# Last attention of an eight-layer kernel: key mask by a minimum on VectorE in place of mask products on TensorE

**Trace summary.** How to read it: one execution, slowest core, us unless ns; L and a number is a source line. 1 busy time by engine, 2 the same in 40 slices (tenths; PEclk the granted TensorE clock), 3 DMA queues, 4 the chain that set the end, 5 groups by cost and what they waited for, 6 DMA issues and landing times. The chain is left out here.

```text
span 1349.5 us, 15075 instructions; the slowest of 8 cores (1331.0 to 1349.5 us)
## 1 busy us (share of the span) xinstructions
PE 1019.5 (76%) x4857; PEld 499.5 (37%) x4857; DVE 824.2 (61%) x2076; ACT 493.9 (37%) x716; POOL 305.2 (23%) x208
## 2 busy tenths in 40 slices
PE   4956377776766766879637999699945999955987
PEld 2222123223444433536302332466731334332336
DVE  4799898997666725635645893421244669545524
ACT  3735133332301433243302667433331246631343
POOL 0069498983003414300400000000010000020000
PEclk9668789998658878888856999699975579975558
DMA  2244356663200000010460000000044001001000
GB/s 76 101 156 156 109 187 202 190 200 117 85 0 34 1 1 0 1 45 1 166 148 16 26 13 2 9 0 1 1 169 103 1 11 28 2 1 48 1 1 4
DMA packets 27730, 81.44 MB, mean 60 GB/s; under 512 B 5813, under 2 KB 12597, under 8 KB 26885
## 3 DMA queue, kind: packets, MB, share of 16 engines
q1 hardware_dynamic: 27557, 80.34, 19.1%
q10 hardware_dynamic: 96, 0.15, 0.0%
HBM read 74.58 MB, written 3.93 MB: 58 GB/s over the span
## 5 line engine op out<-in xcount | busy, mean ns | idle before, releaser
L662 DVE TENSOR_TENSOR_SCAN scratch<-psum,scratch 128x1024 f32<-128x1024 f32 x64 | 144.7, 2279 | 2.6 <-POOL scratch L583 1.7
L1408 ACT ACTIVATE scratch<-psum 128x1024 f32<-128x1024 f32 (+1 forms) x96 | 88.5, 953 | 128.8 <-PE psum L1365 80.6
L528 ACT ACTIVATE psum<-weights,small 128x1024 f32<-128x1024 f32 x64 | 71.5, 1118 | 160.7 <-DVE scratch L662 160.7
L2324 DVE SCALAR_TENSOR_TENSOR x_stream<-psum,expert_weights,x_stream 128x128 f32<-128x128 f32 x192 | 54.0, 344 | 99.5 <-PE psum L2236 87.9
L405 PE MATMUL psum<-products,constants 128*128 128x512 f32 x176 | 96.5, 679 | 19.0 <-DVE products L670 19.0
L2236 PEld LDWEIGHTS psum<-weights,scratch 128*128 128x128 f32 x832 | 102.7, 197 | 20.4 <-issue 14.2
L2236 PE MATMUL psum<-weights,scratch 128*128 128x128 f32 x832 | 106.7, 283 | 1.4 <-DVE expert_weights L2157 0.5
L1434 DVE TENSOR_REDUCE small<-psum 128x1 f32<-128x512 f32 x128 | 84.9, 686 | 25.3 <-PE psum L1344 24.2
L1344 PE MATMUL psum<-weights 72*128 72x512 bf16 (+3 forms) x192 | 68.6, 415 | 30.5 <-PEq L68 26.5
L1440 DVE CUSTOM_DVE_ANT_0 scratch<-psum,scratch,small 128x512 bf16<-128x512 f32 (+3 forms) x128 | 67.3, 545 | 38.5 <-PE psum L1344 37.5
L2281 ACT ACTIVATE scratch<-psum,weights 128x512 f32<-128x512 f32 x80 | 55.0, 687 | 88.9 <-PE psum L2221 88.9
(11 more groups left out here) (381 smaller groups left out, 1872.6 us busy)
## 6 DMA issues: line engine op xcount, KB each, us to landing
normed<-bc_rows SPq DMA_DIRECT2D x43, 512.0 KB, 4.8
normed_again<-bc_rows SPq DMA_DIRECT2D x31, 512.0 KB, 4.8
normed_t<-bc_rows SPq DMA_DIRECT2D x10, 512.0 KB, 6.3
weights<-in_retention SPq DMA_DIRECT2D x1, 5066.5 KB, 15.4
weights<-in_wide_experts SPq DMA_DIRECT2D x1, 4193.0 KB, 14.0
weights<-in_gated_layer SPq DMA_DIRECT2D x1, 3868.5 KB, 12.1
weights<-k_parts SPq DMA_DIRECT2D x24, 96.0 KB
weights<-q_parts SPq DMA_DIRECT2D x24, 96.0 KB
```

The costliest lines, as they stand in the source:

```text
L528: nc.scalar.activation(decay[m % 2], delta[b][:, k, :], ACT.Exp, scale=neg_a[:, k, n:n + 1]).then_inc(s_dec, 1)
L662: nc.vector.tensor_tensor_scan(state[:, m % DEPTH, :], decay[m % 2], inp[:, m % DEPTH, :], 0.0, ALU.mult, ALU.add).then_inc(s_st, 1)
L1408: nc.scalar.activation(room_of(n, t)[:, 2 * pair:2 * pair + 2, 0:w], c.psum[:, first:first + 2, 0:w], ACT.Exp, scale=SCORE_SCALE).then_inc ...
```

**Starting point.**

| what | value |
|---|---|
| time, 3 runs | median 1356.92 us (1346.69 to 1369.65) |
| the profiled execution: its time, its span | 1351.21 us, 1349.5 us |
| spans of the 8 cores | 1331.0 to 1349.5 us |
| mean granted TensorE clock, by core | 0.794 to 0.810 |
| PE, DVE, ACT, POOL busy, whole span | 76%, 61%, 37%, 23% |
| the attention stage here, first row product to last step | about 1243 to 1312 us of the span |
| busy in 1266 to 1274 us: PE, DVE, ACT | 8.00, 3.55, 3.03 us of 8.00 |
| busy in 1274 to 1282 us: PE, DVE, ACT | 8.00, 5.54, 1.79 us of 8.00 |
| busy in 1298 to 1306 us: PE, DVE, ACT | 7.61, 0.00, 3.59 us of 8.00 |
| granted clock in each of these | 0.50 |

**Task.**

```python
q = rmsnorm(apply_rope((h @ Wq + bq).reshape(batch, seq, NQ, HD), cos, sin), qn_w)
k = rmsnorm(apply_rope((h @ Wk + bk).reshape(batch, seq, NKV, HD), cos, sin), kn_w)
...
k = jnp.repeat(k, rep, axis=2); v = jnp.repeat(v, rep, axis=2)
scores = jnp.einsum('bthd,bshd->bhts', q, k) / np.sqrt(HD)
causal = jnp.tril(jnp.ones((seq, seq), dtype=bool))
scores = jnp.where(causal[None, None], scores, -jnp.inf)
attn = jax.nn.softmax(scores, axis=-1)
out = jnp.einsum('bhts,bshd->bthd', attn, v)
```

**Change tried.** The two mask products of each key step are left out. Behind the exponential VectorE takes the minimum of the first 32 queries of each head with a table: 3e38 where the key may be seen, 0 where not. The value products wait for that. In the order of work the minimum of step j stands at 1.4 steps behind its key step and the value products at 1.7, where they stood at 1.5; a step is 1.2 row units. The bf16 copy of the mask that was made at the start goes, and the constants grow by the new table.

```diff
@@ own_order
-        items += [(keys + pace * (j + 1.5), "values", (g, j)) for j in range(NTB)]
-        items += [(keys + pace * (NTB + 0.6), "copy", (g,)), (keys + pace * (NTB + 1.7), "finish", (g,))]
+        items += [(keys + pace * (j + 1.4), "keep", (g, j)) for j in range(NTB)]
+        items += [(keys + pace * (j + 1.7), "values", (g, j)) for j in range(NTB)]
+        items += [(keys + pace * (NTB + 0.8), "copy", (g,)), (keys + pace * (NTB + 1.7), "finish", (g,))]
...
@@ own_attention_stage, TensorE, key
                 for x, bank in enumerate(banks):
-                    nc.tensor.matmul(bank[:, :, 0:w_], keys[0:ROWS, g, j * P:(j + 1) * P], queries[0:ROWS, g, 2 * x:2 * x + 2, OWN - w_:OWN],
+                    ins = nc.tensor.matmul(bank[:, :, 0:w_], keys[0:ROWS, g, j * P:(j + 1) * P], queries[0:ROWS, g, 2 * x:2 * x + 2, OWN - w_:OWN],
                                      start=True, stop=True)
-                for x, bank in enumerate(banks):
-                    ins = nc.tensor.matmul(bank[:, :, 0:OWN_ROWS], mask_bf[:, 0:P], c.ident_bf[:, 0:OWN_ROWS].unsqueeze(1).to_broadcast([P, 2, OWN_ROWS]),
-                                           start=False, stop=True, skip_group_check=True)
                 ins.then_inc(s_ks, 1)
 
             def values(g, j):
                 n, w_ = NTB * g + j, width(j)
-                pe.wait_ge(s_exp, n + 1)
+                pe.wait_ge(s_kept, n + 1)
@@ own_attention_stage, VectorE
+            def keep(g, j):
+                n = NTB * g + j
+                part = weights[n % 3][:, :, 0:OWN_ROWS]
+                dve.wait_ge(s_exp, n + 1)
+                nc.vector.tensor_tensor(part, part, kept.unsqueeze(1).to_broadcast([P, HG, OWN_ROWS]), ALU.min).then_inc(s_kept, 1)
+
...
-            run({"rows": rows, "maxima": maxima, "turn": turn, "finish": finish})
+            run({"rows": rows, "maxima": maxima, "turn": turn, "keep": keep, "finish": finish})
...
@@ start
-            nc.vector.tensor_copy(c.own_mask_bf, c.own["mask"]).then_inc(s_ready, 1)
@@ host_layout
+        ("kept", np.where(at[:, None] <= np.arange(OWN_ROWS)[None, :] * SHARE + share, MOST, 0.0)),
@@
-MASKED = -1e30
+MASKED, MOST = -1e30, 3e38
```

More of the change, by code:

```diff
@@ L1638, in own_order, with own_attention_stage @@
         items += [(keys + pace * j, "key", (g, j)) for j in range(NTB)]
-        items += [(keys + pace * (j + 1.5), "values", (g, j)) for j in range(NTB)]
-        items += [(keys + pace * (NTB + 0.6), "copy", (g,)), (keys + pace * (NTB + 1.7), "finish", (g,))]
+        items += [(keys + pace * (j + 1.4), "keep", (g, j)) for j in range(NTB)]
+        items += [(keys + pace * (j + 1.7), "values", (g, j)) for j in range(NTB)]
+        items += [(keys + pace * (NTB + 0.8), "copy", (g,)), (keys + pace * (NTB + 1.7), "finish", (g,))]
     return [(what, at) for _, what, at in sorted(items, key=lambda x: x[0])]
-def own_attention_stage(c, name, q_buf, k_buf, v_all, tiles, weights, sums_t, small_bf, junk, mask, mask_bf):
+def own_attention_stage(c, name, q_buf, k_buf, v_all, tiles, weights, sums_t, small_bf, junk, mask, kept):
     nc = c.nc
@@ L1661, in own_attention_stage @@
     keys = k_buf.rearrange("p (g t) -> p g t", g=NGROUPS)
-    names = "row_scores max_ready key_scores exp_ready values_added sums_copied sums_turned normalised maxima_split maxima_turned maxima_copied rows_set_even rows_set_odd dve"
+    names = "row_scores max_ready key_scores exp_ready values_added sums_copied sums_turned normalised maxima_split maxima_turned maxima_copied rows_set_even rows_set_odd kept dve"
     order = own_order()
     with c.stage(name, names) as (block, sems):
-        s_rs, s_max, s_ks, s_exp, s_pv, s_half, s_turn, s_norm, s_split, s_mt, s_mc, *s_rows, s_dve = sems
+        s_rs, s_max, s_ks, s_exp, s_pv, s_half, s_turn, s_norm, s_split, s_mt, s_mc, *s_rows, s_kept, s_dve = sems
         width = lambda j: OWN - j * OWN_ROWS
@@ L2442, in build @@
     c.own = {n: own_pack[:, o:o + k] for n, (o, _, k) in own_at["at"].items()}
-    c.own_mask_bf = nc.alloc_sbuf_tensor("own_mask_bf16", [P, OWN_SPAN], BF16)[:, :]
     c.loaded, c.loads = [nc.alloc_semaphore(f"operands_loaded_{n}") for n in range(2 * BUFS)], [0] * (2 * BUFS)
@@ L2631, in run_sublayers @@
     weights = [cv.take(HG, OWN) for _ in range(3)]
-    own_attention_stage(c, "a7", q_buf, k_buf, v_all, tiles, weights, [cv.take(OWN) for _ in range(2)], bf(4 * P), junk, c.own["mask"], c.own_mask_bf)
+    own_attention_stage(c, "a7", q_buf, k_buf, v_all, tiles, weights, [cv.take(OWN) for _ in range(2)], bf(4 * P), junk, c.own["mask"], c.own["kept"])
     output_stage(c, "a7out", tiles, own_t, w["wo"], a_own, gate=(w["wg"], w["bg"]), bias=w["bo"])
```

**Outcome.** Change in run time: +0.88%.

| | before | after |
|---|---|---|
| median of 22 runs each | 1357.45 us | 1368.57 us |
| ratio, with its 95% interval | | 1.0088 (1.0059 to 1.0116) |
| span of the profiled core | 1349.5 us (core 6) | 1357.5 us (core 3) |
| spans of the 8 cores | 1331.0 to 1349.5 us | 1339.6 to 1357.5 us |
| mean clock, by core | 0.794 to 0.810 | 0.799 to 0.809 |

The ratio makes 11.9 us of 1357.45 (8.0 to 15.7). The stage alone is 9.8 us longer. When a core reaches this stage differs by some 18 us between cores of one execution, so spans of single executions are poor witnesses. The length of the stage scatters by 0.4 us over the cores before and 1.3 us after, and the rest of this study is read from it.

The account below looks back on a forecast made before the run. The prediction took TensorE, almost gapless at half clock, to bound the kernel where the change acts. Waits of 13.9 us less 4.2 us saved, written as about +9.5 us, gave 1366 us, range 1351 to 1382 (8 in 10).

Parts of the forecast that it names:

- TensorE sets the pace, at half clock: Attention stage, where the change acts: TensorE works almost without a gap at half clock, while VectorE and ScalarE wait for it.
- The 64 mask products are worth 3.8 us in the stream: Key steps on TensorE: removing 32 pairs of mask products gives back 3.8 us, perhaps 5 with their weight loads.
- what TensorE loses is gained in full: Attention stage: work taken off TensorE shortens the time in full, and what it waits for is paid in full.
- A minimum over 128x128 f32 takes 0.28 us: VectorE: 32 added minima, between 225 ns for 64 columns and 426 ns for 256, about 0.28 us each.
- Four steps of a full group wait 1.2 us each: Steps 1, 2, 6, 7: value products wait 1.2 us for the minimum, which stands behind the row's reduction on VectorE.
- Step 3 waits 0.7 us, steps 0, 4 and 5 not at all: Full group: in step 3 a key product between leaves 0.7 us; steps 0, 4, 5 have their minimum before the last row.
- The last group loses 0.5 us at its start: Last group, which has no rows: its start waits about 0.5 us more.
- The sum: Whole program: waits of 13.9 us less a saving of 4.2 us, given as about 9.5 us slower.
- The range, 1351 to 1382 us: Whole program: expected to hold the measured time 8 times in 10, mostly for the scatter of the whole program.
- the rival: Attention stage: each minimum ends in the slack after its exponential, only the saving stays, 1353 us; no separate chance given.

**Why the prediction was right.**

The forecast was 9.5 us slower, 1366 us; the program became 0.88% slower (0.59 to 1.16%), 11.9 us, with a median of 1368.57 us.

**Main cause.** VectorE works in the order of its program: it stood idle for 1.43 us with the data of a minimum ready, as the item ahead of it in the order was still waiting for its row product. In ten steps of the first three groups the new minimum was put there directly behind the reduction of a row product, while on TensorE the value products stand directly behind that same row product. TensorE, which was busy without a gap in the middle of this stage, now stands still until product, reduction and minimum have passed one after the other. Putting only the minimum ahead of the reduction, all else as in the change, took the attention stage from 88.3 to 77.4 us, where it had been 78.5 before the change. These 10.9 us, more than the whole 9.8 us loss of the stage, are the price of the minimum's place in the order.

**Step by step:**

- *TensorE sets the pace, at half clock.* Right. It was busy 8.00 of 8.00 us in each window from 1250 to 1290 us, at a granted clock of 0.50. After the change it was busy 5.8 to 6.6 of 8.00, the clock again 0.50. So no part of the stage's change came from the clock.
- *The 64 mask products are worth 3.8 us in the stream, perhaps 5 with their weight loads (4.2 in the sum), and not their 10.0 us of shown busy time; what TensorE loses is gained in full.* The way of reading was right, and the size too high. Without the products, and with nothing in their place, the stage took 75.5 us, 3.0 us less. Per step it was 0.12 us where rows fill TensorE (key pair to row product 0.74 us before, 0.62 us without). Over the 12 steps behind the last row product it came to 0.08 us each, as 0.2 us of their saving went into a longer wait for a transfer (0.35 to 0.56 us on the same core). So not all was gained in full, and nothing more came from the weight loads. The Trainium skill, TensorE: Matmul & The Clock Gate, section Single matmul latency, has (219 + N) / 1.2 ns for one bf16 product at the lower clock, an estimate of 236 ns for N = 64 and 609 ns for N = 512; the trace has a mean of 250 ns for the mask products, 6% more, and a median of 609 ns for the row products. These are latencies, and they mustn't be added up over a stream: a pair of mask products took 0.12 us of it.
- *A minimum over 128x128 f32 takes 0.28 us, placed between two operations of other sizes.* Right: 0.286 us. A minimum of 128x8 took 0.164 us. The Trainium skill, VectorE: DVE Perf Modes, section The TRN2 errata — SBUF-src ops pay a fixed extra latency per instruction, gives (N + 151) / 0.96 ns for an f32 tensor_tensor add, an estimate of 291 ns and 166 ns here; the trace agrees within 2%.
- *Four steps of a full group wait 1.2 us each, behind a row reduction.* Right in kind and place, a little high in size: in all four the distance from row product to values grew by 1.07 to 1.09 us (1.63 us in place of 0.55 in the first of them), and TensorE stood still for 1.0 us. The term that was too large is the hand from reduction to minimum: the minimum started 0.62 us after the reduction's start (1270.59 to 1271.21), together with the read of the accumulator, where 0.69 us and a read of 0.08 us behind it had been counted.
- *Step 3 waits 0.7 us, steps 0, 4 and 5 not at all.* TensorE stood still for 0.56 us in step 3 and for 0.23 us in step 4. In step 4 the minimum is indeed ahead of the last row's reduction, but still behind the one before it. These small errors partly cancel.
- *The last group loses 0.5 us at its start.* Right: its first values waited 0.69 us for the minimum, where they had waited 0.26 us for the exponential, 0.43 us more. Not counted were three shorter waits of 0.2 to 0.3 us each in the narrowest steps of the last two groups. All these are the price of the stop itself, exponential to VectorE to TensorE, and remain with the minimum placed early.
- *The sum.* The terms as written give 13.9 - 4.2 = 9.7 us, not 9.5. Waits 13.9 us forecast, 12.8 us measured (88.3 with the minimum, 75.5 without minimum and products; TensorE's own waits for the minimum add up to 13.0). Saving 4.2 us forecast, 3.0 us measured. Both were high by about the same, so the forecast net stands close to the 9.8 us of the stage. The good fit of the net owes something to that, and is in part luck.
- *The range, 1351 to 1382 us.* It held 1368.57 us, but it also held the rival's 1353 us, so the time of the whole program alone could not have told the two apart within it. The stage's length and the order experiment do.

**The other ends.** The rival of the forecast, each minimum hidden in the slack behind its exponential and 1353 us, had a true core: the slack was there. In step 1 VectorE stood idle for 1.43 us ahead of the reduction, with the exponential over. But a queue in order can't use it unless the item stands first. With the minimum first, the whole ran at 1.0007 (0.9986 to 1.0027) of the kernel before: the loss gone, no gain that can be measured. That the 9 us of added VectorE work was not the main cost was seen there, and again with the operation cut from 0.287 to 0.164 us in its place behind the reduction: the stage went only from 88.3 to 86.0 us, 0.13 us for each of 18 waits. With products and minimum both in the kernel it took 90.6 us.

**What stays open.** The whole program is longer by 11.9 us (8.0 to 15.7), the stage by 9.8. The difference of 2.1 us lies within the interval. It stood at 1.6 to 2.0 us in the three other kernels with the new table too (minimum early, minimum small, products kept), each time within the interval, and at -1.9 us in the kernel without products and table. Whether the larger constants or anything else outside this stage costs 2 us is so neither shown nor ruled out; no run changed them alone.

**What to carry to other kernels.**

Moving work from a full engine to one with room pays only if the receiving engine reaches that work in time: write down both engines' orders and look for a pair where engine A's next item needs B's item that stands behind one fed by A's item just before. Each such place cost the whole round trip here, 1.08 us, against 0.12 us saved per step. Put the new item ahead of the one that waits for the other engine, and price the removed products by the distance between starts in the stream, not by their busy time.

**What the runs showed of the hardware.**

The granted TensorE clock was 0.50, that is 1.2 GHz, in the windows before the change although PE was shown busy for 8.00 of 8.00 us in each from 1250 to 1290 us, and 0.50 too with 5.8 to 6.6 us busy after it. The Trainium skill, TensorE: Matmul & The Clock Gate, section What's actually happening, says that the lower clock is the default and activity releases it. In this stage no release came: 40 us in which PE was shown busy throughout stayed at the lower clock.

VectorE started an operation that doesn't depend on the accumulator read together with that read (both at 1271.21 us), 0.62 us after the start of a reduction of 0.69 us.
